# Moving the fourth pair's value sums ahead of the next batch's last three key groups

## The edit

`values(B, 3)` moves, in every batch that has a next one (7 of 8 in each of the three attentions), from behind `keys_steady(B + 1, 5)` to directly behind `values(B, 2)`, ahead of `keys_steady(B + 1, 3)`. In the last batch it stays. The order of the work on the other engines, all waits and all buffers are unchanged.

```diff
                     values(B, 2)
                     if more:
+                        values(B, 3)
                         keys_steady(B + 1, 3)
...
                         project(l, 0, 2)
-                    values(B, 3)
+                    if not more:
+                        values(B, 3)
                     if ends:
                         project(l, 2, 3)
```

## The computation

```python
k = (cond @ wk.T + bk).reshape(B, L, H, D).transpose(0, 2, 1, 3)
v = (cond @ wv.T + bv).reshape(B, L, H, D).transpose(0, 2, 1, 3)
scores = jnp.einsum('bhnd,bhld->bhnl', q, k) * inv_sqrt_d + mask[:, None]
attn = jax.nn.softmax(scores, axis=-1)
o = jnp.einsum('bhnl,bhld->bhnd', attn, v)
```

## Where the time went without the edit

| what | before |
|---|---|
| median of 3 executions | 1675.85 us (1674.29 to 1681.8) |
| profiled execution, own time | 1678.25 us |
| its span | 1676.1 us |
| TensorE matmul busy | 1555.6 us (93%) |
| VectorE busy | 1109.7 us (66%) |
| ScalarE busy | 955.4 us (57%) |
| GpSimd busy | 494.0 us (29%) |
| TensorE's share of the chain that ended last | 82% |
| matmuls of `values` (L769): instructions, busy | 4608, 142.7 us |

### One profiled run, no edit

One profiled execution on the slowest core, in us unless ns is written; L12 is line 12 of the kernel. 1 busy time (PEld: TensorE's weight loads), 2 busy tenths in 40 slices (PEclk: granted clock), 3 DMA queues, 4 the chain that ended last, 5 costly groups with the idle time before them and its releaser, 6 DMA issues.

```text
span 1676.1 us, 36435 instructions
## 1 busy us (share of the span) xinstructions
PE 1555.6 (93%) x14186; PEld 1290.3 (77%) x14186; DVE 1109.7 (66%) x2625; ACT 955.4 (57%) x1597; POOL 494.0 (29%) x494
## 2 busy tenths in 40 slices
PE   5999999998998898898999999998999999999986
PEld 3788888876995567786878878776778888888865
DVE  6677777776556554556776777667566666666655
ACT  3666666654554444544665666554475566765653
POOL 1222222205547611552221212204553223442012
PEclk9999999998999998998999999997999999999988
DMA  4111111005630212321211111012120111100020
GB/s 160 43 43 43 43 43 43 2 2 148 189 82 19 56 38 109 87 73 43 65 53 42 54 55 54 2 49 90 38 75 1 39 38 39 38 2 1 2 71 26
DMA packets 40480, 87.99 MB, mean 52 GB/s; under 512 B 7720, under 2 KB 28248, under 8 KB 37112
## 3 DMA queue, kind: packets, MB, share of 16 engines
q1 hardware_dynamic: 38120, 78.96, 14.9%
q0 software_dynamic: 2192, 6.72, 1.4%
HBM read 85.20 MB, written 0.46 MB: 51 GB/s over the span
## 4 chain that ended last, share of the span: by engine, by line
PE 82%; DVE 9%; ACT 3%; POOL 2%; issue 2%; DMA 1%; SPq 0%; DVEq 0%; ACTq 0%; POOLq 0%
PE P L639 40%; PE P L751 16%; PE P L769 8%; PE P L730 7%; PE P L780 2%; PE P L1163 1%; PE P L1154 1%; POOL area L390 1%; PE P L1251 1%; PE P L1135 1%; PE P L1006 1%; POOL win L347 1%; PE P L963 1%; PE P L1104 1%; DVE h L1764 1%
## 5 line engine op out<-in xcount | busy, mean ns | idle before, releaser
L275 POOL TENSOR_TENSOR C<-area,C 128x750 fp32r<-128x750 f32 x92 | 167.3, 1838 | 360.6 <-ACT C L1287 360.6
L1343 ACT ACTIVATE area<-P 125x448 f32<-125x448 f32 x384 | 203.9, 542 | 102.4 <-PE P L751 101.0
L639 PE MATMUL P<-C,ws 128*128 128x500 f32 x864 | 219.2, 403 | 0.5 <-ACT SUP L1328 0.5
L639 PEld LDWEIGHTS P<-C,ws 128*128 128x128 f32 x864 | 160.7, 193 | 36.9 <-issue 7.5
L1929 DVE COPY area<-P 125x448 f32<-125x448 f32 x192 | 119.5, 623 | 92.0 <-PE P L751 91.6
L730 PE MATMUL P<-K,Qm 32*112 32x500 f32 x1728 | 141.6, 418 | 4.7 <-DVE K L1857 1.6
L639 PE MATMUL P<-ws,C 128*125 128x256 f32 x1152 | 145.6, 284 | 0.0
L639 PEld LDWEIGHTS P<-ws,C 128*125 128x125 f32 x1152 | 138.2, 186 | 7.5 <-issue 6.7
L769 PE MATMUL P<-area,v 125*32 125x112 f32 x4608 | 142.7, 264 | 0.8 <-ACT hT L1362 0.7
L769 PEld LDWEIGHTS P<-area,v 125*32 125x32 f32 x4608 | 106.8, 110 | 42.1 <-issue 17.7
L639 PE MATMUL P<-hs,wus_a 128*128 128x448 f32 x444 | 119.8, 390 | 3.7 <-POOL wus_b L323 2.7
(11 more groups left out here) (311 smaller groups left out, 3109.6 us busy)
## 6 DMA issues: line engine op xcount, KB each, us to landing
area<-in_ctxT SPq DMA_DIRECT2D x24, 1500.0 KB, 6.6
wu<-in_up SPq DMA_DIRECT2D x37, 256.0 KB, 3.1
wu<-in_up SPq DMA_DIRECT2D x36, 192.0 KB, 2.9
maskf<-in_mask SPq DMA_DIRECT2D x16, 328.1 KB
wd<-in_down SPq DMA_DIRECT2D x37, 128.0 KB, 2.1
win<-in_wo SPq DMA_DIRECT2D x4, 512.0 KB, 4.6
wd<-in_down SPq DMA_DIRECT2D x18, 96.0 KB, 2.3
maskraw<-in_mask SPq DMA_DIRECT2D x8, 187.5 KB
```

The source lines that it names most:

```text
L275: nc.gpsimd.tensor_tensor(C[:, 1, o, c0:c0 + NCTX // 2], ctxT[:, o, c0:c0 + NCTX // 2], C[:, 0, o, c0:c0 + NCTX // 2].bitcast(F32), ALU.su ...
L639: ins = nc.tensor.matmul(out, w(wi, k), x(xi, k), start=first and j == 0, stop=last and j == 2)
L1343: nc.scalar.activation(PT[0:CT, p % 2, g, 0:4 * PR], P[TURN[g]][0:CT, 0:4 * PR], ACT.Copy).then_inc(sem("pt_act"), 1)
```

## Forecast, written ahead of the run

TensorE sets the pace, but ScalarE's copy of the sums was taken to bound the fifth pair's value sums: 7 x (0.49 + 0.58 + 0.58) = 11.5 us slower, giving 1687 us, 8 times in 10 between 1677 and 1691.

## On the chip

The edit hardly moved the run time (+0.43%).

| what | before | after |
|---|---|---|
| median of 9 executions | 1676.17 us | 1684.98 us (1680.07 to 1688.31) |
| ratio after / before | | 1.0043, 95% interval 1.0027 to 1.0059 |
| span of the profiled execution | 1676.1 us | 1683.2 us |
| one batch, first attention | 41.62 us | 42.22 us |
| one batch, second attention | 41.62 us | 41.90 us |

A forecast was written before the change was run, and what follows sets the result against it.

The forecast's parts named there:

- TensorE's own saving: Per batch on TensorE: pairing the value sums wins 1.06 - 0.58 - 0.35 = 0.13 us, 2.7 us over 21 batches.
- The sizes by attention: Forecast loss per changed batch: 0.49 us in the first attention, 0.58 us in the second and third.
- counted from the end of the sixth key group: `values(B, 4)` starts 1.92 us after that group, which cannot shrink; the group ends 0.58 us later.
- ScalarE's copy of the sums as the limit: `values(B, 4)` waits for this copy, queued behind the sixth key group's copy; about 0.58 us lost per batch.
- Nothing later in the batch gives it back: After `values(B, 4)` starts late, the rest of the batch recovers none of the 0.49 or 0.58 us.
- The strongest way to the other side: Rival: the copy is not the limit, TensorE keeps 0.13 us per batch, ending at 1673 us; no separate chance given.

## Afterwards

### Why the prediction was right in its direction and off in its reasons

It gave 1687 us (1677 to 1691) against 1684.98 measured, slower by 11.5 us by its sum, and 7.2 us (4.5 to 9.9) were found. It put 0.65 on slower by over 0.5% and 0.31 on within 0.5%; 0.43% (0.27 to 0.59) is on the second side, but too near the line to tell. The direction, the main cause (a chain on other engines behind the sixth key group that starts later, with idle TensorE time where the value sums had been) and TensorE's own saving hold. The sizes by attention do not: forecast were 0.49, 0.58 and 0.58 us a batch, measured 0.60, 0.28 and 0.29. That the first comes near is luck, for more than half of it is a wait that the prediction did not have.

**The main cause.** TensorE does slightly less in the changed order, but the fourth pair's value sums had stood where TensorE would else wait for other engines to read out the last key groups and the sums. Moved ahead, they delay the last three key groups by 0.58 us (0.57 us in the third attention's timeline), and with them all reads behind those, and leave nothing to do meanwhile. What shows it: with ScalarE's copy of the sums and VectorE's making of the mask moved earlier and VectorE's read of the fifth key group cut short, all in the changed kernel, the batches fell from 42.22, 41.90 and 50.04 us (first to third attention) to 41.50, 41.52 and 49.63 us, below those of the kernel before (41.62, 41.62, 49.75); the mask and the short read given to the kernel before changed none of its batches.

**TensorE's own saving, 0.13 us a batch: right.** With the waits gone, batches were 0.10 to 0.12 us shorter than before.

**The step that failed: "counted from the end of the sixth key group" the fifth pair's value sums start 1.92 us later, "and that cannot shrink by earlier value sums".** It shrank, by 0.30 us in the third attention: TensorE's sixth group ended at 1359.54 us (the score round's start at 1360.18 less its idle 0.64) and the value sums started at 1361.16, 1.62 us later. The prediction read from the missing idle time that ScalarE went straight from the key copy into the copy of the sums. It had not: in the kernel before that copy started 0.07 us after the key copy's end (1355.19 against 1355.12), while in the kernel after it starts 0.11 us before that end. So it had waited 0.18 us, for the very value sums that moved (they ended at 1354.34 + 0.78 = 1355.12), and the row prints no idle time as short as 0.07 us. (The Trainium skill, "ScalarE: Activation LUTs", section "What ACT_TABLE_LOAD costs", says that consecutive ACTIVATEs overlap by about 93 ns, and this trace has 0.11 us.) Another 0.12 us came from the gap between the copy's end and the value sums, 0.17 us before and 0.05 us after: before, TensorE's own 0.36 us between scores and value sums ended last, not the copy. 0.58 - 0.18 - 0.12 = 0.28 us, and 0.28 and 0.29 us were measured in the second and third attention where 0.58 was forecast.

**ScalarE's copy of the sums as the limit: half right.** In the second and third attention two waits share the loss. The score round waits 0.29 us more for VectorE's read of the fifth key group (0.64 us of idle time in the third attention, where the prediction had 0.35), then the value sums about 0.1 us for the copy. Copying earlier by itself gave back 0.1 us a batch; cutting the read short by itself gave nothing, for the copy then took over the whole wait (0.77 us of idle time ahead of the value sums, 0.45 with the read whole); both together gave back everything. The 0.29 and 0.1 us, less the 0.12 us that TensorE saves, make 0.27 of the 0.28 and 0.29 us a batch that were lost. The read was not in the prediction at all.

**"Nothing later in the batch gives it back": true, but something later adds to it.** In the first attention the fifth pair's value sums started only 0.19 us later in their batch, less than the 0.49 us forecast. But VectorE reads the sixth key group, makes a mask (0.93 us) and takes two scores before it copies the sixth pair, and the seventh pair's turn waits 0.32 us for that copy. Making the mask earlier took 0.36 us off a batch of the first attention and nothing off the others. A batch lost 0.60 us, of which 0.19 and 0.36 make 0.55.

**The strongest way to the other side** (the copy is no limit and TensorE wins 0.13 us a batch) did not come about: it needs the waits for the copy and for the key read gone, and in the first attention that of the turn as well.

### What to carry to other kernels

When work moves on a busy engine, ask what it covered where it stood: list every read by other engines that starts at the step before it and is needed by the step behind it, and give each its own time, since the one that ends last takes over when another is mended. A missing idle time in a row does not say that an instruction started at once; compare its start with how close the same pair of instructions follow each other where nothing is waited for. And in a kernel whose whole time spreads by half a per cent and more, a batch length that repeats to hundredths of a microsecond tells waits of 0.1 us apart that the total cannot.

### What the runs showed that was not expected

A wait of TensorE ahead of a score round, which came from VectorE's read of a key group, was put down to "issue" by the profile; a gap of 0.35 us stands there without any wait. Only cutting that read short, which brought the gap from 0.64 to 0.35 us, showed that 0.29 us were a wait. And of two waits in line the later hid the earlier: copying the value sums earlier was worth 0.01 us a batch in the first attention by itself and 0.20 us once the turn's wait behind it was gone.
